# Layer 0's attention scores on four row tiles of the array, with the turns of TensorE, VectorE and ScalarE written in another order

## Chip, cores, metric

The kernel runs on one core of one Trainium2 chip. The metric is the device time of one execution in microseconds. An execution ends when the last engine of the core is done.

## What is computed

A block of two layers over x (4 batches, 512 tokens, 256 channels) with a context of 64 tokens of 192 channels for each batch. Each layer adds gated cross attention and a gated feed-forward part to x:

```
x = x + tanh(g_xattn[0]) * attention0(layernorm(x), ctx)
x = x + tanh(g_ffn[0])   * experts0(layernorm(x))
x = x + tanh(g_xattn[1]) * attention1(layernorm(x), ctx)
x = x + tanh(g_ffn[1])   * mlp1(layernorm(x))

def attention0(query, key_value):            # 16 heads of 16 channels
    q = (query @ Wq + bq), k = (key_value @ Wk + bk), v = (key_value @ Wv + bv)
    attn = clip(einsum('bhqd,bhkd->bhqk', q, k) * scale, -CLAMP, CLAMP)
    attn = softmax(attn)
    return einsum('bhqk,bhkd->bqhd', attn, v) @ Wo + bo
```

The change lies in attention0 alone. One row of its scores is 16 heads times 64 keys, 1024 numbers.

## The kernel before

`attention0` treats the 2048 tokens as 16 tiles of 128 tokens. Products are made of three passes of rounded operands (high by high, low by high, high by low), in f32r. What is not a product of that kind is f32. Every engine has its own loop over turns `i`, in which each stage works on the tile `i - n` that its place in the pipeline gives it, if that is one of 0 to 15. The order in which the stages stand in an engine's turn is written by hand; engines meet by semaphores that count tiles.

- TensorE: `transpose_tokens` (normed tokens to channels on rows; the later part of it transposes the next stage's tokens, `AHEAD` turns behind), `queries` (for two tiles at once, in even turns), `scores`, `transpose_probs` (eight 128x128 transposes of a tile's probabilities into two banks `ps_pt`), `values_of`, `transpose_o`, `outputs`, `route_logits` (the experts' router, for the finished tile), and `values(b)` once for each batch.
- VectorE: `clip` (scores from the banks to SBUF), `maxima` of the scores, `x_low`, `q_low`, `o_low` (low parts), `normalise`, `residual`, `stats_next` (statistics of the next layer norm) and `logits`.
- ScalarE: `exponential`, `probs` (the copy of the transposed probabilities out of the banks, two of 512 columns), the casts `x_high`, `q_high`, `o_high`, the normed tokens (`normed`, `normed_next`, `xn_copy`) and the high parts of the experts' weights.
- GpSimd: `centre` (scores minus maxima, 1024 columns), `rstd_next`, low parts of the experts' weights, and `next_block`.

Scores before: heads have 16 channels, so the 128 channel rows of one group `g` of two hold 8 heads. The keys stand in a block form `blockk`, 128 rows by 8 x 64 columns, zero outside a head's own rows, and one matmul of 128 rows and 512 columns gives the scores of 8 heads. Six such matmuls (2 groups, 3 passes) give a tile, into the banks `ps_scores0` and `ps_scores1`. `blockk` is held for two batches; VectorE makes batch 0's, and GpSimd's `next_block` makes the next ones, one of four products in a turn, in turns 0 to 11.

Of the eight banks: two scores, two transposed probabilities, and one each for tokens, queries, attention output, and the output product. A score tile in SBUF has three buffers (`NS`).

Of the kernel before, what the change touches and what calls it, by code (L numbers as in the profile page):

```python
# [13 lines left out]
ALU = mybir.AluOpType  # L14
# [107 lines left out]
def attention0(nc, c, x, ctxt, wq0, wk0, wv0, wo0, rows, xres, xn_dram, cst, gates, mhalf, wg, w1, w2, ffn, lg, second):  # L122
# [8 lines left out]
    with ExitStack() as ctx:  # L131
# [9 lines left out]
        def bank(name):  # L141
            return ctx.enter_context(nc.psum_tensor(f"a0_{name}", [P, 512], F32))
# [20 lines left out]
        bkh, bkl = (sbuf(f"blockk_{h}", [P, 2, KC, 8 * KV], F32R) for h in ("hi", "lo"))  # L163
# [50 lines left out]
        FIRST, LAST, AHEAD = -5, TILES + 8, 9  # L214
# [11 lines left out]
        def batch_keys(a, b, g):  # L226
            return a[:, g, b * KV:(b + 1) * KV].rearrange("p (o k) -> p o k", o=1).broadcast_to([P, 8, KV])

        def block_heads(a, b, g):
            return a[:, b % 2, g, :].rearrange("p (h k) -> p h k", k=KV)  # L230

        def over_keys(a):
            return a.rearrange("p (h o) -> p h o", o=1).broadcast_to([P, 8, KV])
# [4 lines left out]
        with nc.Block() as block:  # L238
# [26 lines left out]
            def _(pool):  # L265
# [13 lines left out]
                def rstd_next(t):  # L279
                    p = t % 2  # L280
                    pool.wait_ge(ve2d, t + 1)
                    pool.tensor_tensor(rs2[:, p:p + 1], ve2[:, p:p + 1], mhalf[:], ALU.pow).then_inc(rs2d, 1)
# [6 lines left out]

                def next_block(t):  # L290

                    b, n = t // TPB + 1, t % TPB
                    (dst, src), g = ((bkh, kgh), (bkl, kgl))[n % 2], n // 2
                    pool.wait_ge(klo, 1)
                    if b >= 2:
                        pool.wait_ge(s_ready, TPB * (b - 1))
                    pool.tensor_tensor(block_heads(dst, b, g), batch_keys(src, b, g).bitcast(F32), over_keys(c("mask")), ALU.mult).then_inc(blocked, 1)
# [9 lines left out]
                for i in range(FIRST, LAST):  # L307
# [4 lines left out]
                    if 0 <= i < TILES - TPB:  # L312
                        next_block(i)
# [7 lines left out]
            def _(act):  # L321
# [75 lines left out]
                def probs(t):  # L397
                    if t >= 1:
                        act.wait_ge(o_ready, t)
                    for g in range(2):  # L400
                        act.wait_ge(pt_ready, 2 * t + g + 1)
                        act.copy(pt[:, g * 512:(g + 1) * 512], ps_p[g][:]).then_inc(ptd, 1)  # L402
# [16 lines left out]
                for i in range(FIRST, LAST):  # L419
# [6 lines left out]
                    if has(i - 1):  # L426
                        exponential(i - 1)
# [1401 lines left out]
```

## Time and profile before

| | us |
|---|---|
| median of 3 runs | 534.84 |
| lowest, highest | 534.49, 538.24 |
| the profiled execution | 534.72 |
| its span, first to last instruction | 532.8 |

Busy in the span: TensorE's matmuls 448.0 us (84%), its weight loads 373.6, VectorE 334.2 (63%), ScalarE 275.6 (52%), GpSimd 296.1 (56%). The mean granted clock of TensorE is 0.920 of 2.4 GHz. Attention0 ends near 154 us; the experts, layer 1's attention and the mlp follow, each behind a barrier. A row of the timeline gives the start and the duration in us, the engine (PE is TensorE's matmuls, PEld its weight loads, DVE is VectorE, ACT ScalarE, POOL GpSimd), the line, the operation, what it writes and reads, how many were merged, and in brackets how long the engine stood idle before it and what released it.

### The profile page before, as it was taken

The page shows a single profiled execution, that of the slowest core. Times are in us where ns is not written, and L with a number is a line of the kernel's source. Part 1 is how long each engine was busy: PE and PEld are TensorE (multiplying, and loading weights), DVE is VectorE, ACT ScalarE, POOL GpSimd, SP SyncE. Part 2 cuts the span into 40 slices and gives each one's busy share as a digit, 9 for nine tenths or more (in the row PEclk, how much of TensorE's full clock was granted, in tenths as well). Part 3 has the DMA queues.
Part 4 walks back from the last instruction along what each step waited for, and adds up shares of the span by engine and source line. Part 5 has one row for each costly group of instructions (what it writes and reads, how often), then busy time and mean ns, then how long its engine had stood idle before and what let it go on. Part 6 is the DMA issues. An engine that isn't in the chain of part 4 may idle for free. (4 is left out here: it accounts for less than half of the span.)

```text
span 532.8 us, 8433 instructions
## 1 busy us (share of the span) xinstructions
PE 448.0 (84%) x2606; PEld 373.6 (70%) x2607; DVE 334.2 (63%) x802; ACT 275.6 (52%) x593; POOL 296.1 (56%) x300
## 2 busy tenths in 40 slices
PE   6287999999969979999999668459999799847885
PEld 4266999998856458888888546349887699744443
DVE  4747788877448324444444267578899798651764
ACT  2156688778637335556655426055445355403872
POOL 3326788869630123666665474278888687723110
PEclk9699999999869889999999997679999999966997
DMA  8980000000030043333333432000000000000112
GB/s 262 332 240 1 11 21 21 23 20 22 31 98 2 20 99 104 105 100 102 106 104 84 149 98 67 23 10 20 21 21 10 12 1 1 2 20 0 33 47 79
DMA packets 27588, 33.55 MB, mean 63 GB/s; under 512 B 3041, under 2 KB 22945, under 8 KB 27553
## 3 DMA queue, kind: packets, MB, share of 16 engines
q1 hardware_dynamic: 21984, 21.57, 12.9%
q0 software_dynamic: 3456, 9.44, 6.5%
q10 hardware_dynamic: 2112, 2.10, 1.3%
q8 instruction: 19, 0.31, 0.3%
q14 instruction: 17, 0.13, 0.1%
HBM read 23.66 MB, written 9.44 MB: 62 GB/s over the span
## 5 line engine op out<-in xcount | busy, mean ns | idle before, releaser
L1045 POOL DMA_INDIRECT ffn_gathered_tile<-normed_tokens,ffn_token_of_slot x38 | 36.5, 960 | 48.4 <-PE moe_ps_xt L1060 48.1
L1150 DVE TENSOR_TENSOR moe_at_lo<-moe_ps_at,moe_at_hi 128x256 fp32r<-128x256 f32 x40 | 17.0, 425 | 47.3 <-ACT moe_at_hi L1122 47.3
L287 POOL TENSOR_TENSOR a_scores<-a_scores,a_score_max 128x1024 f32<-128x1024 f32 x16 | 30.5, 1904 | 28.3 <-DVE a_score_max L525 28.1
L1404 PE MATMUL att_ps_y<-a_b_hi,att_pt_hi 128*128 128x256 f32 x128 | 37.7, 294 | 5.4 <-DVE att_pt_lo L1498 5.4
L1441 POOL TENSOR_TENSOR att_scores<-att_scores,att_recip 128x1024 f32<-128x1024 f32 x16 | 30.4, 1899 | 17.1 <-DVE att_recip L1492 17.1
L1094 PE MATMUL moe_ps_h<-ffn_w_hi,moe_xt_hi 128*128 x80 | 38.9, 487 | 0.8 <-DVE moe_xt_lo L1146 0.8
L1404 PE MATMUL att_ps_y<-a_b_hi,att_pt_lo 128*128 128x256 f32 x128 | 36.8, 288 | 0.0
L1404 PE MATMUL att_ps_y<-a_b_lo,att_pt_hi 128*128 128x256 f32 x128 | 36.8, 287 | 0.0
L1132 ACT COPY moe_expert_tile<-moe_ps_y 128x256 f32<-128x256 f32 x40 | 14.9, 372 | 41.8 <-issue 33.8
L1445 POOL TENSOR_TENSOR att_scores<-att_scores,att_score_max 128x1024 f32<-128x1024 f32 x16 | 32.1, 2006 | 4.6 <-DVE att_score_max L1502 4.6
L700 PE MATMUL a_ps_o<-a_blockv,a_pt 128*128 128x34 f32 x256 | 30.6, 275 | 3.1 <-ACT a_pt L402 2.5
L700 PEld LDWEIGHTS a_ps_o<-a_blockv,a_pt 128*128 128x128 f32 x256 | 30.1, 193 | 4.2 <-ACT a_pt L402 4.2
L1094 PE MATMUL moe_ps_h<-ffn_w_hi,moe_xt_lo 128*128 x80 | 32.1, 401 | 0.0
L1094 PE MATMUL moe_ps_h<-ffn_w_lo,moe_xt_hi 128*128 x80 | 32.0, 400 | 0.0
L301 POOL TENSOR_TENSOR ffn_w_lo<-ffn_w_lo,ffn_w_hi 128x512 fp32r<-128x512 f32 (+1 forms) x32 | 31.6, 1004 | 0.0
L1243 POOL DMA_INDIRECT foldv_gathered<-expert_out,slots x22 | 21.5, 975 | 17.1 <-DVE xres L1287 6.3
L1404 PEld LDWEIGHTS att_ps_y<-a_b_hi,att_pt_hi 128*128 128x128 f32 x128 | 24.9, 194 | 8.6 <-DVE att_pt_lo L1498 8.2
L1386 PE MATMUL att_ps_scores<-a_keys_hi,att_xt_hi 128*128 128x512 f32 x64 | 27.5, 429 | 0.0
L1050 POOL TENSOR_TENSOR a_keys_lo<-a_keys_raw,a_keys_hi 128x256 fp32r<-128x256 f32 x32 | 23.7, 739 | 6.3 <-ACT a_keys_hi L1137 5.7
L1426 ACT CAST att_pt_hi<-att_ps_pt 128x512 fp32r<-128x512 f32 x32 | 17.3, 589 | 17.5 <-PE att_ps_pt L1373 17.1
L1386 PE MATMUL att_ps_scores<-a_keys_hi,att_xt_lo 128*128 128x512 f32 x64 | 26.0, 406 | 0.0
L519 DVE TENSOR_SCALAR a_scores<-a_ps_scores 128x512 f32<-128x512 f32 x32 | 20.6, 686 | 8.4 <-PE a_ps_scores L679 8.4
(273 smaller groups left out, 1503.1 us busy)
## 6 DMA issues: line engine op xcount, KB each, us to landing
expert_out<-moe_expert_tile SPq DMA_DIRECT2D x40, 128.0 KB
ffn_w_lo<-in_w SPq DMA_DIRECT2D x8, 512.0 KB
xres<-in_x ACTq DMA_DIRECT2D x4, 512.0 KB, 8.4
ffn_w_lo<-in_w SPq DMA_DIRECT2D x8, 256.0 KB
normed_tokens<-a_xn SPq DMA_DIRECT2D x16, 128.0 KB, 1.7
out<-xres SPq DMA_DIRECT2D x8, 256.0 KB, 2.2
foldk_wide<-in_wqt SPq DMA_DIRECT2D x2, 512.0 KB, 3.5
foldv_wide<-in_wo SPq DMA_DIRECT2D x2, 512.0 KB, 3.7
```

The source lines that it names most:

```text
L287: pool.tensor_tensor(heads(sc[:, p, :]), heads(sc[:, p, :]), wide(mx[:, t % 2, :], KV), ALU.subtract).then_inc(cent, 1)
L301: pool.tensor_tensor(lo[:, n, :], lo[:, n, :].bitcast(F32), hi[:, n, :].bitcast(F32), ALU.subtract)
L519: dve.tensor_scalar(sc[:, t % NS, g * 512:(g + 1) * 512], ps_s[g][:], CLAMP, -CLAMP, ALU.min, ALU.max).then_inc(clipd, 1)
L700: mm = nc.tensor.matmul(ps_o[:, j * PW:(j + 1) * PW], pt[:, j * P:(j + 1) * P], vb[:, t // TPB, j, :], start=True, stop=True)
L1045: pool.indirect_dma_start(xg[:, j % 2, :], None, xn_dram, bass.IndirectOffsetOnAxis(ap=token[:, j:j + 1], axis=0)).then_inc(x_in[j % 2], 16)
L1050: pool.tensor_tensor(part(second.keys_lo, n), part(second.keys_raw, n), part(second.keys_hi, n).bitcast(F32), ALU.subtract)
L1094: mm = nc.tensor.matmul(ps_h[:, p, :], l, r, start=(n == 0), stop=(n == KC * PASSES - 1))
L1243: pool.indirect_dma_start(yg[:, t % DEPTH, n, :], None, ys_dram, bass.IndirectOffsetOnAxis(ap=slots[:, n, t:t + 1], axis=0)).then_inc(g_in ...
L1386: mm = nc.tensor.matmul(ps_s[:, p, half, :], l, r, start=(n == 0), stop=(n == KC * PASSES - 1))
L1404: mm = nc.tensor.matmul(ps_y[:, 0, 0:C], l, r, start=(n == 0), stop=(n == PAIRS * PASSES - 1))
L1441: pool.tensor_tensor(heads(sc[:, p, :]), heads(sc[:, p, :]), wide(rc[:, p, :]), ALU.mult).then_inc(normd, 1)
L1445: pool.tensor_tensor(heads(sc[:, p, :]), heads(sc[:, p, :]), wide(mx[:, p, :]), ALU.subtract).then_inc(cent, 1)
```

## The change

Scores are computed on four row tiles of 32 rows. A row tile holds two heads, so its product has 32 rows and 128 columns, with its own bank: one bank per row tile `w`, and in it 128 columns for each group `g`. A tile of scores takes 24 matmuls (2 groups, 3 passes, 4 row tiles) in place of 6. The keys' block form shrinks to two heads side by side for each batch, and is kept for all four batches; VectorE makes it in the four products that made batch 0's before, with a mask of two columns (`odd`), and `next_block` is gone. The four score banks include the two of the transposed probabilities, so `transpose_probs` waits for the clip of the turn before, and `scores` waits for the copies of the transposed probabilities, three tiles back. The values of batches 2 and 3, which use the same banks, move from behind scores 0 to ahead of them. The turns are written in another order: on TensorE `scores` and `values_of` follow the transposes, router and tokens; on VectorE the residual, then `x_low`, `q_low`, `o_low`, `logits`, the maxima of the tile before, the clip, `normalise` and the statistics; on ScalarE the exponential and the next stage's tile are a turn later. The pipeline is one turn longer.

```diff
-        bkh, bkl = (sbuf(f"blockk_{h}", [P, 2, KC, 8 * KV], F32R) for h in ("hi", "lo"))
+        ROW_TILES, ROWS_OF = P // (HP * D0), HP * D0
+        bkh, bkl = (sbuf(f"blockk_{h}", [P, B, KC, HP * KV], F32R) for h in ("hi", "lo"))
+        odd = sbuf("head_in_pair", [P, HP])
...
-        ps_s0, ps_s1, ps_p0, ps_p1 = bank("ps_scores0"), bank("ps_scores1"), bank("ps_pt0"), bank("ps_pt1")
+        ps_s = bank("ps_scores", ROW_TILES)
...
-        ps_s, ps_p = (ps_s0, ps_s1), (ps_p0, ps_p1)
+        ps_p = (ps_s[:, 2], ps_s[:, 3])
...
-        FIRST, LAST, AHEAD = -5, TILES + 8, 9
+        FIRST, LAST, AHEAD = -5, TILES + 9, 11
...
-                    if 0 <= i < TILES - TPB:
-                        next_block(i)
...
-                    if has(i - 1):
-                        exponential(i - 1)
-                    if has(i - 5):
-                        normed_next(i - 5)
+                    if has(i - 2):
+                        exponential(i - 2)
+                    if has(i - 7):
+                        xn_copy(i - 7)
+                    if has(i + 4) and i + 4 > 0:
+                        x_high(i + 4)
+                    if has(i - 6):
+                        normed_next(i - 6)
...
-                        dve.tensor_scalar(sc[:, t % NS, g * 512:(g + 1) * 512], ps_s[g][:], CLAMP, -CLAMP, ALU.min, ALU.max).then_inc(clipd, 1)
+                        dve.tensor_scalar(sc[:, t % NS, g * 512:(g + 1) * 512].rearrange("p (w n) -> p w n", w=ROW_TILES),
+                                          ps_s[:, :, g * P:(g + 1) * P], CLAMP, -CLAMP, ALU.min, ALU.max).then_inc(clipd, 1)
...
                 for i in range(0, LAST):
                     if has(i - 5):
                         residual(i - 5)
-                        stats_next(i - 5)
-                    if i % 2 and has(i + 1):
-                        q_low((i + 1) // 2)
                     if has(i + 3):
                         x_low(i + 3)
-                    if has(i - 7):
-                        logits(i - 7)
+                    if i > 0 and i % 2 == 0 and has(i):
+                        q_low(i // 2)
+                    if has(i - 4):
+                        o_low(i - 4)
+                    if has(i - 8):
+                        logits(i - 8)
+                    if has(i - 1):
+                        maxima(i - 1)
                     if has(i):
                         clip(i)
-                    if has(i - 4):
-                        o_low(i - 4)
                     if has(i - 3):
                         normalise(i - 3)
-                    if has(i):
-                        maxima(i)
+                    if has(i - 5):
+                        stats_next(i - 5)
...
                 def scores(t):
                     b, u, ts = t // TPB, t // 2, slice(t % 2 * P, (t % 2 + 1) * P)
                     pe.wait_ge(qlo, KC * (u + 1))
-                    pe.wait_ge(blocked, 4 * (b + 1))
-                    if t >= 1:
+                    if t == 0:
+                        pe.wait_ge(blocked, 4)
+                        pe.wait_ge(vdone, HP * B)
+                    else:
                         pe.wait_ge(clipd, KC * t)
+                    if t >= 3:
+                        pe.wait_ge(ptd, 2 * (t - 2))
                     for g in range(KC):
-                        for n, (l, r) in enumerate(split3(qh[:, u % 2, g, ts], ql[:, u % 2, g, ts], bkh[:, b % 2, g, :], bkl[:, b % 2, g, :])):
-                            mm = nc.tensor.matmul(ps_s[g][:], l, r, start=(n == 0), stop=(n == PASSES - 1))
+                        for n in range(PASSES):
+                            for w in range(ROW_TILES):
+                                rows_of = slice(w * ROWS_OF, (w + 1) * ROWS_OF)
+                                l, r = split3(qh[rows_of, u % 2, g, ts], ql[rows_of, u % 2, g, ts], bkh[rows_of, b, g, :], bkl[rows_of, b, g, :])[n]
+                                mm = nc.tensor.matmul(ps_s[:, w, g * P:(g + 1) * P], l, r, start=(n == 0), stop=(n == PASSES - 1), tile_position=(w * ROWS_OF, 0))
                     mm.then_inc(s_ready, 1)
 
                 def transpose_probs(t):
                     pe.wait_ge(expd, t + 1)
+                    pe.wait_ge(clipd, KC * min(t + 3, TILES))
...
                     if has(i - 3):
                         transpose_probs(i - 3)
-                    if has(i):
-                        scores(i)
                     if has(i - 4):
                         transpose_o(i - 4)
-                    if has(i - 3):
-                        values_of(i - 3)
-                    if has(i - 4):
-                        outputs(i - 4)
+                    if has(i - 8):
+                        route_logits(i - 8)
                     if has(i + 4) or has(i + 4 - AHEAD):
                         transpose_tokens(i + 4)
...
+                    if i == -1:
+                        values(2)
+                        values(3)
+                    if has(i):
+                        scores(i)
+                    if has(i - 3):
+                        values_of(i - 3)
+                    if has(i - 4):
+                        outputs(i - 4)
```

TensorE in turn 13, before (each row a matmul, with what it writes and reads, the shape of its result and how many follow each other; the eight transposes of probabilities come first):

```order
L689 MATMUL a_ps_pt<-cst,a_scores 128x128 x8
L679 MATMUL a_ps_scores<-a_blockk_hi,a_qt_hi 128x512
L679 MATMUL a_ps_scores<-a_blockk_hi,a_qt_lo 128x512
L679 MATMUL a_ps_scores<-a_blockk_lo,a_qt_hi 128x512
L679 MATMUL a_ps_scores<-a_blockk_hi,a_qt_hi 128x512
L679 MATMUL a_ps_scores<-a_blockk_hi,a_qt_lo 128x512
L679 MATMUL a_ps_scores<-a_blockk_lo,a_qt_hi 128x512
L708 MATMUL a_ps_y<-cst,a_o_normed 128x128 x2
L700 MATMUL a_ps_o<-a_blockv,a_pt 128x34 x8
```

The same turn now, up to the values:

```order
L692 MATMUL a_ps_scores<-cst,a_scores 128x128 x8
L711 MATMUL a_ps_y<-cst,a_o_normed 128x128 x2
L650 MATMUL a_ps_o<-a_wg_raw,a_xnt 128x8 x2
L639 MATMUL a_ps_xt<-cst,a_xn 128x128 x2
L683 MATMUL a_ps_scores<-a_blockk_hi,a_qt_hi 128x128 x4
L683 MATMUL a_ps_scores<-a_blockk_hi,a_qt_lo 128x128 x4
L683 MATMUL a_ps_scores<-a_blockk_lo,a_qt_hi 128x128 x4
L683 MATMUL a_ps_scores<-a_blockk_hi,a_qt_hi 128x128 x4
L683 MATMUL a_ps_scores<-a_blockk_hi,a_qt_lo 128x128 x4
L683 MATMUL a_ps_scores<-a_blockk_lo,a_qt_hi 128x128 x4
L703 MATMUL a_ps_o<-a_blockv,a_pt 128x34 x8
```

The six scores matmuls became six groups of four; the output's transpose, the router and the next tokens moved ahead of them, and the values now follow them directly.

VectorE in turn 10, before, from the residual on:

```order
L530 TENSOR_TENSOR xres<-a_ps_y,xres 128x256
L535 BN_STATS a_ln_next_stats<-xres 128x6
L537 BN_AGGR a_ln_next_mean_var<-a_ln_next_stats 128x2
L541 TENSOR_SCALAR a_ln_next_minus_mean<-a_ln_next_mean_var 128x1
L542 TENSOR_SCALAR a_ln_next_var_eps<-a_ln_next_mean_var 128x1
L488 TENSOR_TENSOR a_xt_lo<-a_ps_xt,a_xt_hi 128x2x128
L512 TENSOR_TENSOR ffn_logits<-a_ps_o,cst 128x8
L519 TENSOR_SCALAR a_scores<-a_ps_scores 128x512 x2
L508 TENSOR_TENSOR a_ot_lo<-a_ps_y,a_ot_hi 128x256
L496 RECIPROCAL a_recip<-a_ps_o 128x16
L498 TENSOR_TENSOR a_o_normed<-a_ps_o,a_recip 128x256
L525 TENSOR_REDUCE a_score_max<-a_scores 128x16
```

VectorE in turn 9 now, also a turn without the queries' low part:

```order
L524 TENSOR_TENSOR xres<-a_ps_y,xres 128x256
L481 TENSOR_TENSOR a_xt_lo<-a_ps_xt,a_xt_hi 128x2x128
L501 TENSOR_TENSOR a_ot_lo<-a_ps_y,a_ot_hi 128x256
L505 TENSOR_TENSOR ffn_logits<-a_ps_o,cst 128x8
L519 TENSOR_REDUCE a_score_max<-a_scores 128x16
L512 TENSOR_SCALAR a_scores<-a_ps_scores 128x512 x2
L489 RECIPROCAL a_recip<-a_ps_o 128x16
L491 TENSOR_TENSOR a_o_normed<-a_ps_o,a_recip 128x256
L529 BN_STATS a_ln_next_stats<-xres 128x6
L531 BN_AGGR a_ln_next_mean_var<-a_ln_next_stats 128x2
L535 TENSOR_SCALAR a_ln_next_minus_mean<-a_ln_next_mean_var 128x1
L536 TENSOR_SCALAR a_ln_next_var_eps<-a_ln_next_mean_var 128x1
```

The low part of the output and the maxima, now of the tile before, moved ahead of the clip; the statistics moved from behind the residual to the turn's end.

## Rows read from the trace of the kernel before

**Rows 1.** Three stretches: length, busy us of PE, PEld, DVE, ACT, POOL, clock, DMA.

```profile
32.40:59.90 27.50, 23.76 (x145) 20.76 (x145) 17.59 (x31) 14.82 (x30) 17.12 (x15) 0.94 0.20 38
59.90:128.70 68.80, 68.80 (x544) 65.01 (x543) 57.17 (x147) 54.58 (x116) 56.62 (x55) 1.00 0.06 21
128.70:154.10 25.40, 19.99 (x140) 18.27 (x139) 11.28 (x43) 16.14 (x41) 17.96 (x24) 0.85 0.09 32
```

**Rows 2.** Timeline of TensorE: transposes of turns 11 to 14, and turn 13.

```profile
98.77 1.07 PE L689 MATMUL a_ps_pt<-cst,a_scores 128*128 128x128 f32 x8
...
104.60 1.07 PE L689 MATMUL a_ps_pt<-cst,a_scores 128*128 128x128 f32 x8
...
111.62 1.07 PE L689 MATMUL a_ps_pt<-cst,a_scores 128*128 128x128 f32 x8
112.45 0.48 PE L679 MATMUL a_ps_scores<-a_blockk_hi,a_qt_hi 128*128 128x512 f32 x1
...
113.93 0.38 PE L708 MATMUL a_ps_y<-cst,a_o_normed 128*128 128x128 f32 x2
114.15 1.87 PE L700 MATMUL a_ps_o<-a_blockv,a_pt 128*128 128x34 f32 x16
115.86 0.36 PE L718 MATMUL a_ps_y<-a_wo_hi,a_ot_hi 128*128 128x256 f32 x1
...
117.32 1.07 PE L689 MATMUL a_ps_pt<-cst,a_scores 128*128 128x128 f32 x8
```

**Rows 3.** Weight loads: timeline (merged), and their page row with the mean ns.

```profile
88.12 1.86 PEld L700 LDWEIGHTS a_ps_o<-a_blockv,a_pt 128*128 128x128 f32 x16
...
91.05 0.53 PEld L653 LDWEIGHTS a_ps_o<-a_wg_raw,a_xnt 128*128 128x128 f32 x4
...
L700 PEld LDWEIGHTS a_ps_o<-a_blockv,a_pt 128*128 128x128 f32 x256 | 30.1, 193 | 4.2 <-ACT a_pt L402 4.2
```

**Rows 4.** Timeline of VectorE, 86 to 98 us.

```profile
86.41 0.88 DVE L503 SCALAR_TENSOR_TENSOR a_qt_lo<-a_ps_q,a_bq_guarded,a_qt_hi 128x256 fp32r<-128x256 f32 x2 [0.41 <-ACT a_qt_hi L391]
...
91.90 0.41 DVE L530 TENSOR_TENSOR xres<-a_ps_y,xres 128x256 f32<-128x256 f32 x1
...
94.03 1.29 DVE L519 TENSOR_SCALAR a_scores<-a_ps_scores 128x512 f32<-128x512 f32 x2 [0.39 <-PE a_ps_scores L679]
...
95.24 0.42 DVE L508 TENSOR_TENSOR a_ot_lo<-a_ps_y,a_ot_hi 128x256 fp32r<-128x256 f32 x1
...
95.96 0.26 DVE L496 RECIPROCAL a_recip<-a_ps_o 128x16 f32<-128x16 f32 x1 [0.31 <-PE a_ps_o L700]
...
96.59 1.21 DVE L525 TENSOR_REDUCE a_score_max<-a_scores 128x16 f32<-128x1024 f32 x1
...
97.72 0.41 DVE L530 TENSOR_TENSOR xres<-a_ps_y,xres 128x256 f32<-128x256 f32 x1
```

**Rows 5.** Timeline of ScalarE: output cast, queries' cast, copies of probabilities.

```profile
94.25 0.37 ACT L408 CAST a_ot_hi<-a_ps_y 128x256 fp32r<-128x256 f32 x1 [0.79 <-PE a_ps_y L708]
...
98.61 0.84 ACT L391 ACTIVATE a_qt_hi<-a_ps_q,a_bq_guarded 128x256 fp32r<-128x256 f32 x2 [0.28 <-PE a_ps_q L667]
...
129.43 1.07 ACT L402 COPY a_pt<-a_ps_pt 128x512 f32<-128x512 f32 x2 [0.16 <-PE a_ps_pt L689]
```

**Rows 6.** Timeline of TensorE in the start.

```profile
35.56 1.03 PE L623 MATMUL a_ps_pt<-a_wv_raw,a_ctx_twice 96*128 96x256 f32 x4
...
49.56 2.24 PE L700 MATMUL a_ps_o<-a_blockv,a_pt 128*128 128x34 f32 x16 [1.50 <-ACT a_pt L402]
...
52.07 1.92 PE L689 MATMUL a_ps_pt<-cst,a_scores 128*128 128x128 f32 x8
```

**Rows 7.** Timeline of the tail.

```profile
128.71 1.07 PE L689 MATMUL a_ps_pt<-cst,a_scores 128*128 128x128 f32 x8
...
142.51 1.97 PE L700 MATMUL a_ps_o<-a_blockv,a_pt 128*128 128x34 f32 x16 [0.56 <-ACT a_pt L402]
...
153.94 0.17 DVE L512 TENSOR_TENSOR ffn_logits<-a_ps_o,cst 128x8 f32<-128x8 f32 x1 [1.18 <-PE a_ps_o L653]
```

More of the change, by code:

```diff
@@ L224, in heads, with keys_twice, blocks, own_head @@
             return a.rearrange("p (h k) -> p h k", k=KV)
[L226 to L233, printed above, removed]
+        def keys_twice(a, g):
+            return a[:, g, :].rearrange("p (b o k) -> p b o k", o=1, k=KV).broadcast_to([P, B, HP, KV])
+        def blocks(a, g):
+            return a[:, :, g, :].rearrange("p b (h k) -> p b h k", k=KV)
+        def own_head():
+            return odd[:].rearrange("p (a h o) -> p a h o", a=1, o=1).broadcast_to([P, B, HP, KV])
         def value_cols(h):
@@ L281, in rstd_next @@
                     pool.wait_ge(ve2d, t + 1)
+                    if t >= 2:
+                        pool.wait_ge(xnd, t - 1)
                     pool.tensor_tensor(rs2[:, p:p + 1], ve2[:, p:p + 1], mhalf[:], ALU.pow).then_inc(rs2d, 1)
@@ L401, in probs @@
                         act.wait_ge(pt_ready, 2 * t + g + 1)
-                        act.copy(pt[:, g * 512:(g + 1) * 512], ps_p[g][:]).then_inc(ptd, 1)
+                        act.copy(pt[:, g * 512:(g + 1) * 512], ps_p[g]).then_inc(ptd, 1)
                 def o_high(t):
@@ L439, in _ @@
                             high_part(w2h, w2l, w2hi, 2 * (i - W2_FROM) + n)
-                    if has(i - 5):
-                        xn_copy(i - 5)
-                    if has(i + 4) and i + 4 > 0:
-                        x_high(i + 4)
                     if has(i + 5) and i + 5 > 0:
@@ L576, in _ @@
                 guarded(bqs[:], c("bq"), KC).then_inc(guard, 1)
+                dve.tensor_reduce(odd[:], c("mask").rearrange("p (w h) -> p h w", h=HP), AX.X, ALU.add).then_inc(guard, 1)
+                dve.wait_ge(guard, 4)
                 dve.wait_ge(khi, 1)
                 for g in range(KC):
-                    dve.tensor_tensor(block_heads(bkh, 0, g), batch_keys(kgh, 0, g).bitcast(F32), over_keys(c("mask")), ALU.mult).then_inc(blocked, 1)
+                    dve.tensor_tensor(blocks(bkh, g), keys_twice(kgh, g).bitcast(F32), own_head(), ALU.mult).then_inc(blocked, 1)
                 dve.tensor_tensor(kgl[:], kg[:], kgh[:].bitcast(F32), ALU.subtract).then_inc(klo, 1)
@@ L583, in _ @@
                 for g in range(KC):
-                    dve.tensor_tensor(block_heads(bkl, 0, g), batch_keys(kgl, 0, g).bitcast(F32), over_keys(c("mask")), ALU.mult).then_inc(blocked, 1)
+                    dve.tensor_tensor(blocks(bkl, g), keys_twice(kgl, g).bitcast(F32), own_head(), ALU.mult).then_inc(blocked, 1)
                 x_low(2)
@@ L683, in transpose_probs @@
                     pe.wait_ge(expd, t + 1)
+                    pe.wait_ge(clipd, KC * min(t + 3, TILES))
                     if t >= 1:
                         pe.wait_ge(ptd, 2 * t)
-                    else:
-                        pe.wait_ge(vdone, HP * B)
                     for j in range(PAIRS):
@@ L751, in _ @@
                         values(1)
+                    if i == -1:
+                        values(2)
[6 more added lines that the diff above has]
+                        outputs(i - 4)
                     if i % 2 == 0 and has(i + 2):
                         queries((i + 2) // 2)
-                    if i == 0:
-                        values(2)
-                        values(3)
-                    if has(i - 6):
-                        route_logits(i - 6)
         nc.clear_and_free_semaphores(used)
```

20 lines of the change are left out of this document (6 added, 14 removed).

## The prediction, made before the changed kernel ran

> **What bounds the kernel now.** I read the table of stretches first [rows 1]. The change touches only attention of layer 0, whose sixteen row tiles of scores are computed from 32.40 to about 125 us. In the middle stretch, eleven turns from 59.90 to 128.70 us, TensorE's matmul row shows 68.80 us busy out of 68.80 at a granted clock of 1.00; VectorE has 57.17, ScalarE 54.58, GpSimd 56.62. A modelled busy share proves little, so I read TensorE's timeline next [rows 2]. A turn can be measured from one transposition of probabilities to the next: 104.60 - 98.77 = 5.83 us for turn 11, 111.62 - 104.60 = 7.02 us for turn 12, which like each even one up to there has a query projection at its end, and 117.32 - 111.62 = 5.70 us for turn 13. None of those rows carries an idle time, so in the middle TensorE is simply issued full. In the stretch before it (27.50 us) TensorE is busy 23.76, and after it (25.40 us) 19.99: there the chain from engine to engine sets the time.
>
> The scores' share of a turn: the first scores matmul starts at 112.45 and the transposition of the attention output behind it at 113.93, so 1.48 us for six matmuls of 512 columns [rows 2]. Values take 115.86 - 114.15 = 1.71 us.
>
> **The price of the new scores.** The same product now is 24 matmuls of 128 columns, each on 32 rows, with a weight load each. No matmul of the kernel runs on part of the rows beside another, so the trace bounds it from two sides only. What the rows do show is that a load and its matmul never come closer than about 0.11 us, however little is streamed: one load lasts 0.19 us, so 16 pairs in values give (1.86 - 0.19)/15 = 0.111 us, and the four router pairs, which stream 8 columns, (0.53 - 0.19)/3 = 0.113 [rows 3]. So the loads set the pitch.
> - If the four loads of a group overlap, a turn has six groups at one pitch: 6 x 0.115 = 0.70 us. This is the lower bound.
> - If each load queues behind the one before, it is 24 x 0.111 = 2.66 us. This is the upper bound, 1.18 us per turn more than before.
>
> I take 0.95: the lower bound plus 0.25 us, an estimate for letting the array run empty on the way into the row tiles and out again (a load that nothing covers lasts 0.19 [rows 3]; twice, with a little of it hidden). My reason for this end: the four tiles read other partitions and write other banks, and each streams a quarter of the columns.
>
> The Trainium skill speaks on both sides. "TensorE: Matmul & The Clock Gate", in LDWEIGHTS (loading the stationary operand), says that the load's time follows the columns and not the rows, so that 32 rows by 128 columns cost as much as 128 by 128; the pitch of 0.11 us agrees with a load-bound stream, and by that rule without overlap the sum would be the upper bound. "TensorEngine Tiling (Array Packing)", in Key Properties, says that different tiles can run loads and matmuls in parallel, and that a change of mode drains the engine; no row here shows either.
>
> **Middle, eleven turns.** TensorE's turn falls from 1.48 to 0.95 for scores, 0.53 us less: 6.49 in turn 12 and 5.30 in turn 11. Does another chain get in the way? Two new waits tie the turn together, since the row tiles use the two banks of the transposed probabilities: transposes wait for the clip before, and scores wait for ScalarE's copies. Put zero at the transposes' start. With ScalarE free, its two copies start 129.43 - 128.71 = 0.72 and last 1.07 [rows 5, 7], so they are out at 1.79. The projection's cast (98.61, 0.84 us) is over at 99.45, 0.68 after its turn's start of 98.77, and does not push them [rows 2, 5]. TensorE reaches scores after the transposes (112.45 - 111.62 = 0.83), the output's transpose (113.93 to 114.15, 0.22) and the token and router work. That work and the six output matmuls fill 115.86 to 117.32; an output matmul has one load, so six at the pitch are about 0.70, and 0.76 is left: 0.83 + 0.22 + 0.76 = 1.81. So copies are there just in time. What is late next is VectorE: the output's cast on ScalarE (0.37) ends at about 2.2, its low part (0.42) at 2.6, logits at 2.8, maxima (97.72 - 96.59 = 1.13) at 3.9, the clip of two (95.24 - 94.03 = 1.21) at 5.15 [rows 4, 5]. That allows a turn of 5.2, under 5.30. VectorE alone: from one residual (91.90) to the next (97.72) are 5.82 us, of which it waited 0.39 ahead of the clip and 0.31 ahead of the reciprocal, so 5.12 of work; with the queries' low part (0.88) 6.0. Both are under TensorE's 5.30 and 6.49. Its new order, maxima a turn later, keeps the sum the same. So the whole difference counts: 11 x 0.53 = 5.8 us off, with nearly no slack in odd turns. The clip keeps its 512 elements, now from four banks: priced at no change, since its input has the same count; 10% on it would be 0.13 us in an odd turn.
>
> GpSimd loses its twelve block products, which lie in its 56.62 of 68.80 us [rows 1] and set no end there, and VectorE builds all four batches in the four products it made before, of as many elements: no price. The small reduce for the head mask lies under ScalarE's key cast.
>
> **Start.** Before, values of batches 2 and 3 stand between scores 0 and scores 1 (35.56 us [rows 6]) and hold ScalarE; now they stand ahead of scores 0, which has to wait for their copies: scores 0 moves from 32.40 to about 34.5, after 2.4 us of those matmuls (35.56 to the next scores near 38) and a copy. From there a turn is shorter: scores 1 near 37.7, scores 2 near 41.5, first transposes near 44, second ones near 48.7 against 52.07, since the copies no longer come 1.50 us late (the wait ahead of values at 49.56 [rows 6]). At the next turn's start, with the list of turn 4 at the durations above, I get 55.7 against 59.90 [rows 1]. But part of the old loss is a clock at 1.2 GHz (these transposes last 1.92 us against 1.07, [rows 6, 7]), after a stretch of gaps, and the new start has gaps too. I book 2.5 of the 4.2.
>
> **Tail.** After the last scores nothing changes in work. Moving the output's, the router's and the tokens' work ahead of values covers the copies' latency (0.56 idle ahead of values at 142.51 [rows 7]) in three turns. The extra turn of the pipeline is empty in the tail and costs order alone: the last statistics now wait behind the last normalise, about 0.6 late; the last logits wait no longer behind those before (about 0.5 back), and turns 16 and 17 lose VectorE's late maxima. Booked: 1.7.
>
> Sum: 2.5 + 5.8 + 1.7 = 10.0 us. The profiled execution took 534.72 with a span of 532.8, next to the median of 534.84; so 524.7, say 525. Nothing behind the barrier near 154 us is touched.
>
> **Rivals.**
> 1. Loads queue. 2.66 instead of 0.95 in 16 turns is 27.4 us against the 10.0: 552. It decides on the other side; break-even is at 0.95 + 10.0/16 = 1.58 us per turn, 66 ns per pair. For it: no group of these rows has a pitch under 0.111. Against it: that pitch is of loads that all need the same rows. Chance 0.21.
> 2. Half overlap, or emptying dearer than booked, or the tied chain (clip, transposes, copies, scores) longer than 5.3: gains eaten up. With 1.3 to 1.7 us for scores, 530 to 537, say 534. For it: copies and TensorE meet within 0.02 us in an odd turn; a late ScalarE would open gaps, and gaps bring 1.2 GHz, as at 52.07. Chance 0.17.
> 3. More than forecast: scores at 0.70 (another 0.25 x 16 = 4 us) and the whole 4.2 at the start: 519. Chance 0.10, within the faster side.
> 4. My forecast, 520 to 529: 0.52.
>
> **Numbers.** A measurement of this kernel can tell about 1% from no change, that is 529.5 to 540.2. Faster 0.62, same 0.17, slower 0.21. The range 518 to 543 leaves out most of the first rival and little else.
>
> **What would show it.** Scores of a tile near 1 us from first load to the end, the 24 matmuls in six bunches of nearly equal starts; a spacing of 0.11 between all 24 would prove rival 1. Turns of 6.5 and 5.3 in the middle with no idle on TensorE; if instead rows show TensorE waiting for the copies or the clip, rival 2. First transposes near 44, logits of the last tile near 144 instead of 153.94 [rows 7]. The forecast is wrong above all if the loads do not overlap.

## Result and the profile after

| | before | after |
|---|---|---|
| median (runs) | 534.97 us (10) | 548.39 us (10) |
| lowest, highest | 529.53, 541.25 | 539.29, 555.28 |
| ratio, 95% interval | | 1.018 [1.012, 1.025] |
| span of the profiled execution | 532.8 | 549.5 |
| TensorE's mean granted clock in it | 0.920 | 0.876 |

The change made the kernel slower by about 2%, where 525 us, 2% faster, was forecast. The ratio compares the shorter executions alone; this profile is of a longer one (551.7 us), so its sum below is near the upper end. The last experiment brings a second profile of the same kernel.

Three stretches of the changed kernel, cut at the same events as [rows 1]: the transposes of turn 5, those of turn 16, and the first product behind the barrier (length, busy us of PE, PEld, DVE, ACT, POOL, clock, DMA):

```profile
32.40:57.43 25.03, 21.61 (x229) 19.22 (x228) 16.57 (x30) 13.70 (x29) 12.21 (x10) 0.86 0.23 41
57.43:138.64 81.21, 77.92 (x731) 73.88 (x730) 55.09 (x143) 52.48 (x113) 48.46 (x45) 0.82 0.05 18
138.64:171.05 32.41, 26.75 (x152) 24.44 (x151) 11.65 (x47) 17.70 (x43) 20.41 (x26) 0.66 0.07 25
```

The kernel before, with the third stretch cut at the same product, at 155.36:

```profile
59.90:128.71 68.81, 68.81 (x545) 65.02 (x543) 57.18 (x147) 54.59 (x116) 56.63 (x55) 1.00 0.06 21
128.71:155.36 26.65, 19.98 (x141) 18.29 (x140) 11.27 (x43) 16.13 (x40) 17.95 (x24) 0.84 0.09 30
```

The start is 2.5 us shorter (57.43 against 59.90), the eleven turns of the middle are 12.4 longer (81.21 against 68.81), the tail 5.8 longer, and all that follows 1.0 (378.45 against 377.44): 16.7, the difference of the spans. TensorE no longer stands full in the middle, and its clock is 0.82 in place of 1.00.

TensorE's timeline of turn 10, a stretch at the full clock, against [rows 2]:

```profile
93.38 1.04 PE L692 MATMUL a_ps_scores<-cst,a_scores 128*128 128x128 f32 x8
94.78 0.41 PE L711 MATMUL a_ps_y<-cst,a_o_normed 128*128 128x128 f32 x2 [0.37 <-DVE xres L524]
95.03 0.55 PE L650 MATMUL a_ps_o<-a_wg_raw,a_xnt 128*128 128x8 f32 x4
95.44 0.42 PE L636 MATMUL a_ps_xt<-cst,a_xq 128*128 128x128 f32 x2
95.69 0.38 PE L639 MATMUL a_ps_xt<-cst,a_xn 128*128 128x128 f32 x2
96.00 0.33 PE L683 MATMUL a_ps_scores<-a_blockk_hi,a_qt_hi 32*128 32x128 f32 x4
96.17 0.28 PE L683 MATMUL a_ps_scores<-a_blockk_hi,a_qt_lo 32*128 32x128 f32 x4
...
96.61 0.28 PE L683 MATMUL a_ps_scores<-a_blockk_lo,a_qt_hi 32*128 32x128 f32 x4
96.83 1.97 PE L703 MATMUL a_ps_o<-a_blockv,a_pt 128*128 128x34 f32 x16
98.63 0.36 PE L721 MATMUL a_ps_y<-a_wo_hi,a_ot_hi 128*128 128x256 f32 x1
...
100.87 1.03 PE L692 MATMUL a_ps_scores<-cst,a_scores 128*128 128x128 f32 x8
```

Scores take 96.83 - 96.00 = 0.83 us, in six bunches of four, 0.11 apart. The weight loads of the same place, merged by four, against [rows 3]:

```profile
96.11 0.20 PEld L683 LDWEIGHTS a_ps_scores<-a_blockk_hi,a_qt_lo 32*128 32x128 f32 x4
96.22 0.20 PEld L683 LDWEIGHTS a_ps_scores<-a_blockk_lo,a_qt_hi 32*128 32x128 f32 x4
```

Four loads last 0.20 us together, as one of 128 rows did (0.19), so they overlap. But the output's transpose waits for the residual: its row has 0.37 us of idle time. The loss is larger than that. In turn 5, where it waits for nothing, it starts 58.30 - 57.43 = 0.87 us behind the turn's first transpose:

```profile
58.30 0.38 PE L711 MATMUL a_ps_y<-cst,a_o_normed 128*128 128x128 f32 x2
```

Here it starts 94.78 - 93.38 = 1.40 behind, so 0.53 later, which is as much as the new scores were to save in a turn. The turn is 100.87 - 93.38 = 7.49 us. VectorE in that place:

```profile
93.42 0.42 DVE L529 BATCH_NORM_STATS2 a_ln_next_stats<-xres 128x6 f32<-128x256 f32 x1
...
94.17 0.14 DVE L536 TENSOR_SCALAR a_ln_next_var_eps<-a_ln_next_mean_var 128x1 f32<-128x1 f32 x1
94.22 0.41 DVE L524 TENSOR_TENSOR xres<-a_ps_y,xres 128x256 f32<-128x256 f32 x1
```

The statistics, now at the turn's end, stand right ahead of the next residual. The residual reads bank `ps_y`, and the transpose, which writes that bank, now comes directly behind the transposes of probabilities. In three of the six odd turns (5, 7 and 13: 0.68, 0.46 and 0.27 us) another wait stands ahead of scores, that for ScalarE's copies, which stand behind the queries' cast (turn 7, which starts at 71.79; two views, ScalarE and TensorE):

```profile
71.99 0.84 ACT L384 ACTIVATE a_qt_hi<-a_ps_q,a_bq_guarded 128x256 fp32r<-128x256 f32 x2 [3.71 <-PE a_ps_q L664]
72.72 1.07 ACT L395 COPY a_pt<-a_ps_scores 128x512 f32<-128x512 f32 x2
```

```profile
73.94 0.33 PE L683 MATMUL a_ps_scores<-a_blockk_hi,a_qt_hi 32*128 32x128 f32 x4 [0.46 <-ACT a_pt L395]
```

Where the clock is 1.2 GHz, the same matmuls as at 0.12 us come every 0.21:

```profile
84.06 0.41 PE L721 MATMUL a_ps_y<-a_wo_hi,a_ot_hi 128*128 128x256 f32 x1
84.28 0.41 PE L721 MATMUL a_ps_y<-a_wo_hi,a_ot_lo 128*128 128x256 f32 x1
```

In the tail, against [rows 7], TensorE's values wait for VectorE's logits, which stand behind the output's low part (two views, TensorE and VectorE):

```profile
141.84 2.31 PE L703 MATMUL a_ps_o<-a_blockv,a_pt 128*128 128x34 f32 x16 [0.74 <-DVE ffn_logits L505]
...
148.62 2.28 PE L703 MATMUL a_ps_o<-a_blockv,a_pt 128*128 128x34 f32 x16 [0.74 <-DVE ffn_logits L505]
...
155.41 2.24 PE L703 MATMUL a_ps_o<-a_blockv,a_pt 128*128 128x34 f32 x16 [0.73 <-DVE ffn_logits L505]
```

```profile
141.19 0.42 DVE L501 TENSOR_TENSOR a_ot_lo<-a_ps_y,a_ot_hi 128x256 fp32r<-128x256 f32 x1 [1.67 <-ACT a_ot_hi L401]
141.53 0.16 DVE L505 TENSOR_TENSOR ffn_logits<-a_ps_o,cst 128x8 f32<-128x8 f32 x1
...
163.61 0.17 DVE L505 TENSOR_TENSOR ffn_logits<-a_ps_o,cst 128x8 f32<-128x8 f32 x1 [0.23 <-PE a_ps_o L650]
...
165.62 0.17 DVE L505 TENSOR_TENSOR ffn_logits<-a_ps_o,cst 128x8 f32<-128x8 f32 x1 [1.04 <-PE a_ps_o L650]
...
167.62 0.17 DVE L505 TENSOR_TENSOR ffn_logits<-a_ps_o,cst 128x8 f32<-128x8 f32 x1 [1.84 <-PE a_ps_o L650]
...
169.63 0.17 DVE L505 TENSOR_TENSOR ffn_logits<-a_ps_o,cst 128x8 f32<-128x8 f32 x1 [1.84 <-PE a_ps_o L650]
```

The next stage's tile comes two turns later, so at the very end the last tiles go through ScalarE, TensorE and VectorE alone, at 2.0 us each and at a granted clock of 0.50: the last logits are at 169.63 against 153.94. These rows don't yet say what lengthens the tail. TensorE stands idle in it for 32.41 - 26.75 = 5.66 us, and before for 26.65 - 19.98 = 6.67. What grew is its busy time, with 152 matmuls in place of 141 and a clock of 0.66 in place of 0.84.

### The profile page after: what moved, and what is told of

Its sections match the earlier page's. It is cut to its first block and busy times, and to the rows that moved or that the text cites. A ratio compares the mean times of both kernels' runs of the same rounds, so it can differ in the third digit from the quotient of the medians.

```text
span 549.5 us, 9005 instructions
## 1 busy us (share of the span) xinstructions
PE 463.5 (84%) x2894; PEld 390.7 (71%) x2895; DVE 332.5 (61%) x803; ACT 274.3 (50%) x593; POOL 283.9 (52%) x288
## 3 DMA queue, kind: packets, MB, share of 16 engines
q1 hardware_dynamic: 21984, 21.57, 12.4%
## 5 line engine op out<-in xcount | busy, mean ns | idle before, releaser
L1048 POOL DMA_INDIRECT ffn_gathered_tile<-normed_tokens,ffn_token_of_slot x38 | 36.4, 959 | 48.7 <-PE moe_ps_xt L1063 48.3
L703 PE MATMUL a_ps_o<-a_blockv,a_pt 128*128 128x34 f32 x256 | 35.5, 298 | 2.2 <-DVE ffn_logits L505 2.2
L703 PEld LDWEIGHTS a_ps_o<-a_blockv,a_pt 128*128 128x128 f32 x256 | 33.6, 212 | 3.8 <-ACT a_pt L395 2.8
L395 ACT COPY a_pt<-a_ps_scores 128x512 f32<-128x512 f32 x32 | 17.8, 590 | 20.4 <-PE a_ps_scores L692 20.3
L1389 PE MATMUL att_ps_scores<-a_keys_lo,att_xt_hi 128*128 128x512 f32 x64 | 26.1, 408 | 0.0
```

Of the source, the lines that this page charges most:

```text
L395: act.copy(pt[:, g * 512:(g + 1) * 512], ps_p[g]).then_inc(ptd, 1)
L703: mm = nc.tensor.matmul(ps_o[:, j * PW:(j + 1) * PW], pt[:, j * P:(j + 1) * P], vb[:, t // TPB, j, :], start=True, stop=True)
L1048: pool.indirect_dma_start(xg[:, j % 2, :], None, xn_dram, bass.IndirectOffsetOnAxis(ap=token[:, j:j + 1], axis=0)).then_inc(x_in[j % 2], 16)
L1389: mm = nc.tensor.matmul(ps_s[:, p, half, :], l, r, start=(n == 0), stop=(n == KC * PASSES - 1))
```

## Experiments

Two theories. Order: the new order (waits for residual and logits, later next-stage tiles) costs more than the row tiles save. Clock: the row tiles stream less through the array, TensorE is granted a lower clock, and this eats the saving. In the table, "middle" is from the transposes of turn 5 to those of turn 16, "tail" from there to the first product behind the barrier, each with the granted clock of that stretch, in us of one profile. A ratio is to the kernel before, measured beside the run. "Mended" is with the two moves on VectorE that are described below.

| kernel | ratio, 95% interval | middle | tail |
|---|---|---|---|
| before | 1 | 68.8 at 1.00 | 26.7 at 0.84 |
| after | 1.018 [1.012, 1.025] | 81.2 at 0.82 | 32.4 at 0.66 |
| after, again | 1.020 [1.012, 1.028] | 76.3 at 0.89 | 33.2 at 0.67 |
| new order, scores as before | 1.017 [1.008, 1.026] | 72.5 at 1.00 | 32.0 at 0.68 |
| the same, VectorE mended | 1.002 [0.997, 1.006] | 72.8 at 1.00 | 27.3 at 0.76 |
| after, VectorE mended | 1.008 [1.003, 1.012] | 71.9 at 0.94 | 26.7 at 0.76 |
| after, logits alone moved | 1.023 [1.018, 1.029] | 75.4 at 0.89 | 29.0 at 0.78 |
| after, statistics alone moved | 1.014 [1.008, 1.021] | 71.5 at 0.95 | 31.0 at 0.67 |
| after with idle matmuls | 1.022 [1.012, 1.032] | 73.8 at 1.00 | 36.4 at 0.61 |
| before, a quarter of the columns | 0.998 [0.992, 1.004] | 67.7 at 0.97 | 33.9 at 0.57 |
| before, two row tiles | 0.992 [0.987, 0.997] | 66.3 at 1.00 | 25.5 at 0.87 |
| the same, again | 0.992 [0.987, 0.997] | 66.3 at 1.00 | 30.2 at 0.67 |
| before, values early | 0.997 [0.991, 1.002] | 68.8 at 1.00 | 26.7 at 0.84 |
| two row tiles, values early | 1.005 [1.000, 1.010] | 66.4 at 1.00 | 34.0 at 0.56 |

**The new order alone**, with the six full matmuls, banks, waits and `next_block` of before.

```diff
-                            for w in range(ROW_TILES):
-                                rows_of = slice(w * ROWS_OF, (w + 1) * ROWS_OF)
...
+                        for n, (l, r) in enumerate(split3(qh[:, u % 2, g, ts], ql[:, u % 2, g, ts], bkh[:, b % 2, g, :], bkl[:, b % 2, g, :])):
+                            mm = nc.tensor.matmul(ps_s[g][:], l, r, start=(n == 0), stop=(n == PASSES - 1))
```

> The new order of all turns, with the scores, banks, block keys and waits of before (six matmuls of 128 rows and 512 columns, no shared banks). Clock theory (the row tiles give the array too little to stream, and the granted clock falls to 1.2 GHz in stretches of the middle): clock 1.00 from 60 us to the last scores as before, time 531 to 538, no slower than before. Order theory (the new order makes TensorE wait for the residual and the copies, and the gaps bring the low clock): 538 to 548, with stretches at 1.2 GHz in the middle.

542.59 us median against 535.01, the whole ratio of the change. The stretches at 1.2 GHz that the order theory expected in the middle did not come: it is at the full clock, and still 3.7 us longer. In this profile the start is 3.75 us shorter (turn 5 at 56.15), and the tail, 32.0 against 26.7, is the largest loss. TensorE's waits from 55 to 160 us (us in total, times, longest) show the waits for the residual and for the logits, as in the profile after:

```profile
PE a_ps_y L711 <- DVE xres L532: 3.7, 8, 0.7
PE a_ps_o L703 <- DVE ffn_logits L514: 1.9, 3, 0.7
```

So the order loses without any row tile.

**Two row tiles of 64 rows in the old order**, 256 columns each, in the two scores banks. The keys' block form is narrowed to four heads to fit, and the clip reads both banks at once; no stage is moved.

```diff
+                            for w in range(2):
...
+                                mm = nc.tensor.matmul(ps_s[:, w, g * 256:(g + 1) * 256], l, r, start=(n == 0), stop=(n == PASSES - 1), tile_position=(w * ROWS_OF, 0))
```

> The order and the banks of before, but scores on two row tiles of 64 rows with 256 columns each: 12 matmuls, in two banks, so that no bank is shared with the transposed probabilities. Scores should take about 0.8 us against 1.48. Clock theory: the middle shows stretches at 1.2 GHz, and the time is 533 to 545, not 1% faster than before. Order theory: clock 1.00 in the middle and 0.6 us off in 11 to 16 turns, 524 to 529.

532.53 us median. A repeat with more rounds:

> The kernel before with scores on two row tiles of 64 rows and 256 columns, a second time and with more rounds, since its first interval, ratio 0.987 to 0.997, reaches near to no change. If the gain is one of the kernel and not of the chip's state in that hour, 0.988 to 0.998 and about 532; if it was chance, 0.998 to 1.003.

533.13 against 536.50, the same ratio. Its timeline:

```profile
95.93 1.07 PE L696 MATMUL a_ps_pt<-cst,a_scores 128*128 128x128 f32 x8
96.93 0.39 PE L686 MATMUL a_ps_scores<-a_blockk_hi,a_qt_hi 64*128 64x256 f32 x2
97.16 0.28 PE L686 MATMUL a_ps_scores<-a_blockk_hi,a_qt_lo 64*128 64x256 f32 x2
97.27 0.28 PE L686 MATMUL a_ps_scores<-a_blockk_lo,a_qt_hi 64*128 64x256 f32 x2
...
97.84 0.44 PE L715 MATMUL a_ps_y<-cst,a_o_normed 128*128 128x128 f32 x2
98.12 0.89 PE L707 MATMUL a_ps_o<-a_blockv,a_pt 128*128 128x34 f32 x7
```

Scores take 0.91 us in place of 1.48, but start 1.00 behind the transposes in place of 0.83 [rows 2]: going into row tiles costs 0.17. That leaves 0.40 a turn. The output's transpose behind the scores takes 0.06 more (98.12 - 97.84 = 0.28 in place of 0.22). Turn 11 is 0.32 shorter (5.51 against 5.83), turn 12 only 0.18 (6.84 against 7.02), and the middle's 2.5 us are 0.22 a turn; where the rest went is open. The gain is about half of what the order theory expected (524 to 529 us). This is the only kernel measured faster than the one before.

The two profiles of this one kernel also show how far a tail can move with nothing changed, the first run's and then the repeat's:

```profile
128.81:154.31 25.50, 18.50 (x141) 16.79 (x140) 10.84 (x43) 16.17 (x41) 18.15 (x24) 0.87 0.09 31
124.73:154.96 30.23, 23.76 (x140) 21.99 (x140) 10.83 (x43) 16.34 (x41) 18.13 (x24) 0.67 0.08 27
```

The same matmuls take 4.7 us more at a clock of 0.67 than at 0.87. A difference of that size between two tails proves nothing about the kernels.

**The changed kernel with four idle matmuls** of 232 columns ahead of each tile's values, whose results nothing reads, to keep TensorE streaming.

```diff
+                    for _ in range(4):
+                        nc.tensor.matmul(ps_o[:, LG + NE:LG + NE + 232], warm[:, 0:P], warm[:, 0:232], start=True, stop=True)
```

> The changed kernel with four idle matmuls of 128 rows and 232 columns (zeros, into unused columns of the output bank) ahead of each tile's values; they change no result and cost about 0.45 us of TensorE a turn. Clock theory: the granted clock stays at 1.00 in most of the middle and the time falls below the changed kernel's, to 530 to 538. Order theory: 0.45 us more in 16 turns, 545 to 552.

549.15 us median: nothing gained, where the clock theory expected 530 to 538. But the middle is at the full clock throughout:

```profile
58.24:131.99 73.75, 69.75 (x775) 65.41 (x774) 54.64 (x141) 52.27 (x113) 47.62 (x45) 1.00 0.06 19
```

The idle matmuls take 0.55 us (95.27 to 95.82 in this profile), and values are 0.10 shorter behind them: 0.45 a turn, 4.9 in eleven. Without them, but at the full clock, the middle would be about 68.8 (an estimate, 73.75 - 4.9), which is that of before. So the clock is what stands between 69 and the 76 to 81 of the two profiles of after; and at the full clock the change gains nothing in the middle either. Against the two profiles of after this middle is 2.6 to 7.5 us shorter, and the tail 3.2 to 4.0 longer (36.4 at a clock of 0.61).

**The kernel before with a quarter of the score columns** computed in tiles 1 to 15 (128 of 512, work left out).

```diff
+                            cols = slice(0, 512 if t == 0 else P)
+                            mm = nc.tensor.matmul(ps_s[g][:, cols], l, r[:, cols], start=(n == 0), stop=(n == PASSES - 1))
```

> The kernel before, with the six scores matmuls of tiles 1 to 15 cut to 128 of their 512 columns (three quarters of the scores of these tiles are left out): no row tiles, no new order, only less to stream, with scores near 0.75 us. Clock theory: stretches at 1.2 GHz in the middle, and 533 to 545 in spite of the 0.7 us less in each turn. Order theory: clock 1.00 in the middle and 524 to 529.

537.75 us median, no change, though three quarters of the scores' columns are gone. Neither theory's time is met in full: the clock of the middle is 0.97, and 524 to 529 us did not come. In its profile (of an execution of 539.41 us) scores fall to about 0.7 us, but values then wait for logits or copies, the middle gains 1.1 us only, and the tail ran at 0.57.

**VectorE mended**: logits back ahead of the output's low part, statistics ahead of the maxima, in the changed kernel and in the one with the new order alone.

```diff
-                    if has(i - 4):
-                        o_low(i - 4)
                     if has(i - 8):
                         logits(i - 8)
+                    if has(i - 4):
+                        o_low(i - 4)
+                    if has(i - 5):
+                        stats_next(i - 5)
                     if has(i - 1):
                         maxima(i - 1)
...
-                    if has(i - 5):
-                        stats_next(i - 5)
```

> The changed kernel with two moves on VectorE: the statistics go from the turn's end to ahead of the maxima, so that the residual follows the normalise directly, and the router's logits go ahead of the output's low part. Order theory (TensorE waits 0.37 to 0.43 us for the residual in even turns and 0.74 us for the logits in each tail turn, and these gaps also bring the low clock): no such waits, a pair of turns near 12.5 us at full clock against 13.05, no stretch at 1.2 GHz between 55 and 125 us, 533 to 538. Clock theory (four row tiles themselves lower the granted clock): the waits are gone but the stretches at 1.2 GHz stay, 540 to 546.

> The new order with the scores and banks of before, and the same two moves on VectorE. Order theory: the middle's eleven turns fall from 72.5 us to about 69 and three tail turns lose 0.7 us each; 534 to 538. If the order's cost lies elsewhere (the next stage's tile later, in the tail): no change from 542.6.

537.59 and 535.36 us. The wait of values for logits is gone in both, and the tail falls to 26.7 and 27.3. Middle and tail of the changed kernel, then of the one with full rows:

```profile
58.34:130.26 71.92, 68.96 (x731) 64.28 (x730) 55.24 (x145) 51.76 (x113) 46.90 (x44) 0.94 0.06 20
130.26:156.96 26.70, 22.95 (x152) 20.48 (x151) 11.90 (x45) 17.53 (x43) 21.32 (x28) 0.76 0.09 30
57.33:130.10 72.77, 69.05 (x533) 64.19 (x531) 55.17 (x144) 51.97 (x113) 54.21 (x51) 1.00 0.06 19
130.10:157.43 27.33, 23.25 (x152) 20.74 (x151) 12.31 (x47) 17.53 (x43) 21.81 (x28) 0.76 0.09 30
```

The middle of the new order with full rows stays at 72.8, where about 69 was expected, since other waits take the place of those removed; in one turn of it ("issue" is a wait whose cause the profile does not show):

```profile
77.68 0.41 PE L711 MATMUL a_ps_y<-cst,a_o_normed 128*128 128x128 f32 x2 [0.49 <-DVE xres L532]
...
79.67 0.47 PE L682 MATMUL a_ps_scores<-a_blockk_hi,a_qt_hi 128*128 128x512 f32 x1 [0.75 <-issue]
```

Between the two kernels only the scores differ, with their banks, their block form and the waits that the shared banks bring; the order of the turns is the same. The one with row tiles has no shorter time (1.008 against 1.002) and the lower clock in the middle (0.94 against 1.00), though TensorE stands idle there for less: 71.92 - 68.96 = 2.96 us against 72.77 - 69.05 = 3.72. So the idle time alone does not lower the clock. The time of the changed kernel, mended, is in the range of the order theory (533 to 538), but the stretches at 1.2 GHz that it excluded are still there. Both kernels still pass the next stage's last tiles through at 2.0 us each, and their tails are no more than 0.7 us longer than before: the later tiles alone do not cost the 5.8.

**One move at a time**, in the changed kernel.

> The changed kernel with one move on VectorE: the logits stand ahead of the output's low part again. Both VectorE moves together took 548 to 537.6. If the logits' place behind the low part is what costs the tail, the wait of the values for the logits (0.74 us, in the last three turns) goes, the stretch from the last full turn's transposes (T16) to the first product behind the barrier falls from 32.4 to 27 to 29 us, and the time is about 543; the middle's eleven turns stay near 81 us and keep the output's transpose waiting 0.4 us for the residual. If the statistics' place is what costs the tail as well, it stays at 31 to 32 and the time at 547.

> The changed kernel with the other move on VectorE alone: the statistics ahead of the maxima. If the residual behind the statistics at the turn's end is what makes the middle's turns longer, the wait of the output's transpose for the residual goes, eleven turns take 72 to 74 us instead of 81.2, and the time is about 541; the tail keeps the values' wait for the logits and stays near 31 us. If it is the logits' place that costs nearly all, this gives 547 and the kernel with the logits moved 538.

544.14 and 540.95 us. With the logits moved the tail is 29.0 us in place of 32.4, the middle 75.4 at 0.89, as in the second profile of the unmended kernel (76.3 at 0.89). With the statistics moved the output's transpose no longer waits in the middle, which takes 71.5 at 0.95, and the tail is 31.0. In the ratios only the two together stand apart from the change, and their intervals just touch; 1.023 for the logits alone shows no gain, so its 3.4 us are a reading of profiles, and smaller than what the tail of one kernel moved above. What speaks for the logits is all eight profiles in the new order together: with the logits ahead of the low part the tails are 26.7, 27.3 and 29.0 at clocks of 0.76 to 0.78, with the logits behind it 31.0 to 36.4 at 0.61 to 0.68.

**The values of batches 2 and 3 early**, alone in the kernel before, and with two row tiles.

```diff
-                    if i == 0:
+                    if i == -1:
                         values(2)
                         values(3)
```

> The kernel before with nothing changed but the values of batches 2 and 3, ahead of scores 0 instead of behind. Both theories: the start gains as in the order-only kernel, where the turn at 59.90 us began at 56.15; 531 to 534. If the gain came from the later exponential instead: no change, 535.

> Two row tiles of 64 rows in the order of before, with the values of batches 2 and 3 ahead of scores 0. Order theory: the two gains add, 527 to 530. Clock theory: the shorter start and the thinner scores bring 1.2 GHz stretches in the start, 531 to 535.

533.36 us, not to be told from no change, and 535.61 with the two row tiles, ratio 1.005 [1.000, 1.010], worse than those alone, where 527 to 530 was expected. Its profile has the middle of the two row tiles (66.4 at 1.00) and a tail of 34.0 at 0.56; why the two gains don't add is open. In the profile of the values alone turn 5 begins at 56.15 us in place of 59.90. But with the values where they were it begins anywhere from 58.39 to 62.49 in the profiles of the other kernels in the old order, so a gain of the start is likely and its size is not shown.

**The changed kernel again.**

> The changed kernel as it is, a second time, with more rounds and another profile. Its first profile (span 549.5 us) had the middle's eleven turns in 81.2 us at a granted clock of 0.82, and the tail in 32.4 at 0.66. If the 1.2 GHz stretches are a matter of how one execution falls, a profile of a shorter run has the middle at 70 to 76 us and a clock of 0.90 or more there, with the same waits (the output's transpose for the residual, scores for the copies, values for the logits), the tail again near 32, and a span near 540. If the order's waits alone made the middle long, it is near 80 again whatever the clock. The ratio to the kernel before should be 1.012 to 1.025 again.

550.83 us against 535.59. The ratio came as expected. The span of 549.9 missed the expected 540, with waits of the same kinds in the middle (for the residual 2.0 us in all, for the copies 1.1) and a length of 76.3 there; the loss moved: start 59.92 (nothing gained), middle 7.5 longer, tail 6.5, the rest 3.0. The middle's length goes with the clock that was granted, not with the waits alone. In the tail values wait for the logits only twice, for 0.44 and 0.30 us, and it is no shorter.

## Why the prediction was wrong, point by point

- **Price of the new scores: right.** Booked 0.95 us, between 0.70 and 2.66; measured 0.83 to the values' start, and with the 0.15 to 0.18 by which the first bunch starts later behind the tokens' transposes (0.31 against 0.13 to 0.16 in the kernel with the new order alone) about 1.0. Values became 0.10 longer (1.80 against 1.70 there), which was not booked. The first rival, loads that queue (552 us), comes near the measured time by luck: a bunch has one pitch of 0.11, not four. The Trainium skill, in "TensorEngine Tiling (Array Packing)", Key Properties, says that different tiles can run loads and matmuls in parallel; these rows agree.
- **Middle, 5.8 us off: wrong; this is the step that failed.** The term "11 x 0.53" took TensorE's turn as its own work and looked at the chains for ScalarE's copies, the clip and VectorE's sum, but not at the bank `ps_y`: the output's transpose was to stand 0.9 us behind the turn's start in place of 2.3, and the residual that must read that bank first now stands behind normalise and statistics, which makes it 1.4. "Copies are there just in time" let them start 0.72 behind the turn's start and scores at 1.81; in an odd turn the queries' cast holds ScalarE until 0.93, and in turn 7 scores start at 73.94 - 71.79 = 2.15. With values' 0.10 that leaves turns of 5.57 (turn 7) and 7.49 (turn 10) at the full clock, where 0.53 off the turns before gives 5.30 (5.83 - 0.53) and 6.71 (7.24 - 0.53). Their sum, 13.06, is that of such turns before (7.24 + 5.83 = 13.07): all of the saving gone, with no loss yet.
- **The clock in the middle: missed.** It was taken as 1.00. All five profiles with four row tiles and no idle matmuls have 0.82 to 0.95 there; all with full rows, with two row tiles, or with the idle matmuls have 1.00, and the one with narrow columns 0.97. By the estimate of 68.8 at the full clock, this is where a zero became 7.5 to 12.4 us. These two steps together take the middle from 5.8 us off to 7.5 to 12.4 us on.
- **Start, 2.5 us off: met in the first profile, in part by luck** (57.43 against 59.90), and not in the second (59.92). The way there was not the one forecast: the first transposes are at 45.18 and the second at 50.48, where 44 and 48.7 were said. Old-order profiles with the values in the old place differ by 4 us there.
- **Tail, 1.7 us off: wrong by sign**, 5.8 and 6.5 us longer. "The last logits wait no longer" overlooked that logits, now behind the low part, hold the bank that values need (three waits of 0.74 in the first profile, 0.44 and 0.30 in the second), and the sum had no term for the clock. TensorE's idle time in the tail is not longer than before (5.66 us against 6.67); its busy time is, at a clock of 0.66. The experiment with the new order alone shows the same tail (32.0 at 0.68) without row tiles, and the logits moved back bring 26.7 to 29.0. How the logits' place brings the lower clock is not shown.
- **Rivals.** The second, gains eaten by a longer chain and by 1.2 GHz after gaps, comes nearest, but its 534 us is 14 short. Its half overlap did not happen, and one of the two waits it did not name: it had the clip, the transposes, the copies and the scores, not the residual. Its low clock came, and not from the gaps alone: with full rows in the new order the middle has as much idle time and a clock of 1.00. Every kernel with four row tiles also has scores waiting for the copies of the shared banks (1.1 to 1.4 us in the middle), so whether the row tiles alone would lower the clock is not shown.

What stays open: how much of 1.018 is the order and how much the clock. With full rows the order alone gives 1.017; with VectorE mended the row tiles stand at 1.008 against 1.002, and their intervals overlap. The two losses overlap too, and the runs don't separate them to less than half a per cent.

## What to carry to other kernels

A shorter operation on the engine that is issued full gains only what the next chain allows: list for every bank who must have read it before its new writer, and where that reader now stands in its own engine's turn. Change the tiling first in the old order; here that gave 0.8% in each of two measurements, with a small edit, while the new order took back more than four row tiles could bring. That 0.8% is near the edge of what can be told from no change, and it was gone in the kernel that also had the values early (1.005). Compare stretches of two profiles only with their granted clocks beside them: the tail of one kernel was 25.5 us in one profile and 30.2 in the next.

## What was not expected of the hardware

- Four weight loads of 32 rows in four row tiles last 0.20 us together, and a bunch of four matmuls of 128 columns has a pitch of 0.11 us; two row tiles of 64 rows by 256 columns have 0.12. So four tiles save hardly more than two.
- Going into row tiles costs 0.15 to 0.18 us once in a turn, by how much later the first bunch starts. The Trainium skill, in "TensorEngine Tiling (Array Packing)", Key Properties, has it that a change of mode drains the engine; the later start agrees with it in kind.
- With the same order on every engine, row tiles in place of full rows lowered the middle's granted clock from 1.00 to 0.94 (VectorE mended) though TensorE's matmuls are as busy: 68.96 us of 71.92 against 69.05 of 72.77. Four idle matmuls a turn kept it at 1.00 in the middle, which was 73.75 us in place of 81.21 and 76.33, but the tail then ran at 0.61 and the kernel was no faster.
